# A selective-scan kernel: the decay of every fourth unit moved from PSUM to SBUF, and the spreads of two units issued as four row blocks

### What does this kernel compute?

```python
dt = softplus(einsum('blr,dr->bld', dt_r, dt_w) + dt_b)
A = -exp(A_log)
def step(h, inp):
    dt_t, x_t, B_t, C_t = inp
    da = exp(dt_t[..., None] * A)
    h = da * h + (dt_t * x_t)[..., None] * B_t[:, None, :]
    y = einsum('bdn,bn->bd', h, C_t)
    return (h, y)
...
```

### What was edited?

The decay of every unit now goes to SBUF, into `da` with the unit's number modulo three; ScalarE makes it one unit ahead for every unit, and its wait is for the unit three back. VectorE's scan in a fourth unit thus reads `da` and `dxb`. TensorE issues the spreads of units s and s + 1 together where s % 4 == 0, from the four blocks of 32 rows and into both slots of `ps_x`; where s % 4 == 2 it issues one unit's spread, as before.

```diff
-                            if not by_pool(s):
+                            if s % 2 == 0:
 
                                 wait(pe, h_ready, U - 1)
-                                for j in range(2):
-                                    row = 32 * (2 * (m % 2) + j)
-                                    ins = mm(ps_x[:, s % 2, j, :], xsel[row:row + 32, m // 2, :],
-                                             dtx[row:row + 32, tile, :], True, True)
-                                ins.then_inc(x_ready, 1)
+                                for v in (s, s + 1) if s % 4 == 0 else (s,):
+                                    for j in range(2):
+                                        row = 32 * (2 * (v % 2) + j)
+                                        ins = mm(ps_x[:, v % 2, j, :], xsel[row:row + 32, m // 2, :],
+                                                 dtx[row:row + 32, tile, :], True, True)
+                                    ins.then_inc(x_ready, 1)
...
-                    wait(act, h_ready, i * UN + sv - (1 if by_pool(sv) else NDA))
+                    wait(act, h_ready, i * UN + sv - (NDA - 1))
                     for j in range(2):
-                        at = ps_x[:, sv % 2, j, :] if by_pool(sv) else da[:, before(sv) % NDA, j, :]
-                        ins = nc.scalar.activation(at, dtb[:, sv % NDT, j, :], ACT.Exp,
+                        ins = nc.scalar.activation(da[:, sv % NDA, j, :], dtb[:, sv % NDT, j, :], ACT.Exp,
...
-                        if S and by_pool(s):
-                            decay(r, s)
-                        if S and s + 1 < UN and not by_pool(s + 1):
+                        if S and s + 1 < UN:
                             decay(r, s + 1)
...
+                            decay = da[:, s % NDA, :, :]
                             if by_pool(s):
-                                decay, bu = px, dxb[:, slot, :, :]
+                                bu = dxb[:, slot, :, :]
                                 wait(dve, u_pool, 2 * (r * UP + (s // 4 + 1)))
                             else:
-                                decay, bu = da[:, before(s) % NDA, :, :], px
+                                bu = px
                                 wait(dve, x_ready, done + 1)
```

### What does the profiler show before the change?

The page is one execution under the profiler, slowest core; times in us unless marked ns, Lnnn a source line. Parts: engine busy times, 40 slices in busy tenths (PEclk is TensorE's granted clock), DMA queues, the critical chain, the costliest instruction groups (busy, mean ns, idle before and its releaser), DMA issues. The chain is left out here.

```text
span 8932.9 us, 122160 instructions
## 1 busy us (share of the span) xinstructions
PE 8134.2 (91%) x30116; PEld 2887.5 (32%) x30116; DVE 7607.8 (85%) x9313; ACT 6009.5 (67%) x10074; POOL 6440.9 (72%) x3744
## 2 busy tenths in 40 slices
PE   2999999999999999999999999999969979979998
PEld 1222222222222222222222222222215545545554
DVE  4889899999999999999988999999867757758888
ACT  2777777777777777777776777767736645546666
POOL 0788888888888888888888888888865523333333
PEclk9999999999999999999999999999969989989999
DMA  6777777777777777777776777777758865556553
GB/s 146 186 187 190 191 198 192 196 196 197 200 189 201 200 192 193 199 198 192 195 197 185 200 193 198 197 194 197 192 143 194 187 183 148 148 129 142 121 126 92
DMA packets 869415, 1609.36 MB, mean 180 GB/s; under 512 B 81857, under 2 KB 247617, under 8 KB 858370
## 3 DMA queue, kind: packets, MB, share of 16 engines
q1 hardware_dynamic: 862594, 1530.05, 67.9%
q10 hardware_dynamic: 4608, 50.33, 1.3%
q0 software_dynamic: 1792, 25.17, 0.7%
HBM read 1345.18 MB, written 260.05 MB: 180 GB/s over the span
## 5 line engine op out<-in xcount | busy, mean ns | idle before, releaser
L789 POOL TENSOR_TENSOR p<-h,c_t 128x1024 f32<-128x1024 f32 x1536 | 3645.0, 2376 | 714.4 <-DVE h L753 693.4
L753 DVE TENSOR_TENSOR_SCAN h<-da,hst,ps_x 128x512 f32<-128x512 f32 x2304 | 2813.2, 1263 | 0.0
L745 DVE TENSOR_TENSOR ps_x<-ps_x,b_t 128x512 f32<-128x512 f32 x2304 | 1483.3, 689 | 458.6 <-PE ps_x L414 445.8
L414 PE MATMUL ps_pp<-xin,taps 96*128 96x512 f32 (+1 forms) x4608 | 1699.0, 608 | 29.0 <-ACT xin L702 29.0
L414 PE MATMUL ps_x<-dtx,xsel 32*128 32x512 f32 x4608 | 1407.0, 664 | 201.2 <-DVE h L753 201.2
L600 ACT ACTIVATE da<-dtb,a_neg 128x512 f32<-128x512 f32 x2304 | 1526.2, 711 | 69.6 <-issue 50.7
L789 POOL TENSOR_TENSOR dxb<-dxb,b_t 128x512 f32<-128x512 f32 x768 | 1019.5, 1327 | 152.3 <-DMA dxb<-dx_rows 151.7
L753 DVE TENSOR_TENSOR_SCAN h<-ps_x,hst,dxb 128x512 f32<-128x512 f32 x768 | 939.8, 1265 | 105.3 <-ACT ps_x L600 101.1
L414 PEld LDWEIGHTS ps_pp<-xin,taps 96*128 96x128 f32 (+1 forms) x4608 | 565.8, 162 | 1127.7 <-issue 1033.3
L414 PE MATMUL ps_pp<-xa,wm 128*128 128x512 f32 (+3 forms) x2048 | 752.9, 701 | 169.8 <-ACT zs L605 147.8
L414 PE MATMUL ps_y<-p,ysel 128*32 128x512 f32 x6144 | 864.1, 636 | 6.0 <-POOL p L789 6.0
(11 more groups left out here) (155 smaller groups left out, 12409.8 us busy)
## 6 DMA issues: line engine op xcount, KB each, us to landing
dtb<-dt_rows SPq DMA_DIRECT2D x3072, 256.0 KB, 5.2
dxb<-dx_rows SPq DMA_DIRECT2D x768, 256.0 KB, 4.7
dt_rows<-dt SPq DMA_DIRECT2D x192, 256.0 KB, 3.6
dx_rows<-dtx SPq DMA_DIRECT2D x192, 256.0 KB, 5.1
b_xt<-in_x SPq DMA_DIRECT2D x32, 1536.0 KB, 13.2
b_dl<-delta_chunks SPq DMA_DIRECT2D x32, 1536.0 KB, 17.8
spectrum<-b_fa SPq DMA_DIRECT2D x128, 384.0 KB, 6.1
b_at<-spectrum SPq DMA_DIRECT2D x64, 768.0 KB, 8.8
```

Source lines behind the costliest of these rows:

```text
L414: return nc.tensor.matmul(out, lhsT, rhs, start=start, stop=stop)
L745: nc.vector.tensor_tensor(bu[:, j, :], bu[:, j, :], b_t[:, par, b, :], ALU.mult)\
L753: ins = nc.vector.tensor_tensor_scan(h[:, s % NH, j, :], decay[:, j, :], bu[:, j, :], hst[:, 2 * s + j:2 * s + j + 1], ALU.mult, ALU.add)
L789: return nc.gpsimd.tensor_tensor(out, a, b, op)
```

### How long did it take before?

| what | before |
|---|---|
| median of 3 executions | 8970.54 us |
| lowest to highest | 8944.15 to 8987.23 us |
| the profiled execution, its own time | 8934.85 us |
| its span in the trace | 8932.9 us |
| TensorE busy (matmul) | 8134.2 us, 91% |
| VectorE busy | 7607.8 us, 85% |
| GpSimd busy | 6440.9 us, 72% |
| ScalarE busy | 6009.5 us, 67% |
| mean granted TensorE clock | 0.956 |

### Did it help?

New time over old: 1.0205, so slower.

The changed kernel takes 9147.05 us, median of 4 executions (9142.31 to 9157.68), beside 8964.14 us for the kernel before (8944.15 to 8987.23, 4 executions). The ratio is 1.0205, with a 95% interval of 1.0178 to 1.0232: the change makes the kernel 2% slower, by 183 us.

The account below looks back on a forecast made before the run. VectorE's program was taken to set the scan stage's pace. From 8970 us, less 350 of waits given back, plus 1090 of scans held by GpSimd, came about 9710; predicted 9700 us, 8 in 10 between 9300 and 10000.

Parts of the forecast that it names:

- The mechanism and the direction: Fourth-unit scans with both inputs in SBUF and GpSimd instructions reading SBUF exclude each other; slower by over 0.5%, chance 0.85.
- the size of the hold: Fourth-unit scans waiting for GpSimd's products: first 1.2 us, second 1.6, so 2.8 us for each of 384 units, 1090 us.
- on the path that sets the end: The scans' 1090 us of waits for GpSimd lie on VectorE's path and count in full towards the kernel's time.
- The gain of the rest: VectorE's waits for the decay and TensorE's spread: all of the first and over half of the second back, about 350 us.
- the decay's 112: VectorE's wait for the fourth unit's decay, 112 us over all 64 runs, expected back in full.
- the spread's 418: VectorE's wait for TensorE's spread, 418 us over all 64 runs, over half expected back.
- GpSimd's added time: GpSimd, held back as well, adds 15 us to its 85 in a run of 99, staying just below VectorE's new pace.
- The other side: Fourth-unit scans may not be held by GpSimd at all: only the 350 us count, about 8650 us; faster by over 0.5%, 0.12.

### Why was the prediction wrong?

The main cause of the measured outcome: the change moved the second of two large inputs of VectorE's scan in every fourth unit from PSUM to SBUF, and with both inputs there the scan and GpSimd's products shut each other out. The mean of these 768 scans went from 1265 to 2217 ns, 731 us in all (741 by the single records below, counted from 1.25 us), and with operations in their place that GpSimd doesn't hold the changed kernel took 8807.55 us instead of 9147.05. Leaving TensorE as before and moving only the decay, the kernel was 3.56% slower; with the scans' second input read from PSUM in that same kernel it was 0.55% slower.

- **The mechanism and the direction were right.** The prediction said that both inputs in SBUF would let GpSimd hold the scans, from the product dt * x, which took 655 ns at best and 1890 on average. By the Trainium skill, "SBUF — State Buffer", section "Who interferes with whom", a VectorE instruction with two SBUF inputs contends with a GpSimd one that reads SBUF and not with one that only writes it. The traces agree on both: 2217 ns beside reading products, 1418 ns when the largest of them was replaced by a fill.
- **The first step that failed was the size of the hold.** By the prediction "the first of a unit's two scans should wait 1.2 us", and the second 1.6: 2.8 us a unit, 1090 us in all. Where a first scan is held the wait is indeed 1.37 us, but only 168 of 384 are; the second waits 1.66 us in 308 of 384. That makes 1.93 us a unit and 741 us. The mean of dt * x was taken for a scan at another point of the program. GpSimd's product with C waits for the scan of the unit before, so that at the start of a fourth unit's first scan GpSimd has often run out of work: it was idle there in 208 of the 384 units, and none of those first scans was held. That product becomes ready just then and catches the second scan instead.
- **The second step that failed, of about the same weight, was taking the hold as time "on the path that sets the end"**, added in full to a gain worked out apart from it. Of the 741 us only about 340 reached the end (9147 less 8808; at most 424, since the operations put in the scans' place kept VectorE busy for 84 us more than free scans). In the profiled executions, the kernel with held scans has 8285.4 us of VectorE busy and 858.6 us idle, the one with unheld operations 7596.5 and 1211.0: 689 us more busy, 352 us less idle. Most of that is VectorE's wait for TensorE's spread, 383.7 us without holds and 84.1 with them. While VectorE is held, TensorE catches up with its spreads, and a wait that would have followed is paid already. The prediction let VectorE's program alone set the pace; between 1000 and 6000 us of the kernel before TensorE was busy for 4718 us and VectorE for 4556, so a part of any longer VectorE time only fills waits for the other engine.
- **The gain of the rest was put too high.** Forecast were 350 us (all of the decay's 112 and over half of the spread's 418). Without holds the rest of the change gained 1.74%, 156 us. In the trace of the changed kernel 466 us of idle time are gone, which looks like more than the forecast, but mostly since the holds cover it. The decay's part gave nothing by itself: with its move alone and unheld scans the kernel was 0.55% slower than before, the decay's 101 us of waits being replaced by 152 us more for TensorE's spread. The spreads issued together were what gained: with held scans 1.5 points, about 135 us, and with unheld ones 2.3 points, about 205 us (from 0.55% slower to 1.74% faster, the scans of the one being replaced by copies in the other).
- **GpSimd's added time was put too high as well**, at 15 us in each of the 64 runs through the stage: its busy time rose from 6440.9 to 6881.0 us, 6.9 us each. That it stays below VectorE's pace was right.
- **The sum.** 8970 - 350 + 1090 gave 9710 us. The measured sizes, 8964 - 156 + 340, give 9148 us, but only because both come from the one run at 8808 us. The forecast was 563 us too long: 349 from the size of the hold (1090 less 741) and about 400 from adding it in full (741 less 340), less 194 for the gain that was put too high (350 less 156); the rest is the start at 8970 in place of 8964. The two main errors pointed the same way, and the third hid a part of them.
- **The other side**, scans that GpSimd doesn't hold at all and a time of 8650 us, did not come about; the run nearest to it, with unheld operations, took 8808 us.

Two things stay open: why the wait for TensorE's spread grew by more than the decay's wait that went, and whether TensorE's granted clock took a part of the gain. Between 1000 and 6000 us it was 0.95 in the run with unheld operations and 0.97 in the kernel before; what that cost was not isolated.

### What carries over to other kernels?

Before a VectorE operand goes from PSUM to SBUF beside a busy GpSimd, look at whether the instruction will then have two large inputs in SBUF, and at any instruction of that kind already in the trace: a wide gap between its least and mean duration is the sign. Size the hold by what GpSimd has ready at that very point, not by its busy share. Then don't add the hold to the gains as if they were apart: on an engine that also waits for others, a longer instruction first uses up the waits behind it, so its cost and the gain from removing those waits are in part the same microseconds.

### What did the runs show of the hardware?

- A copy by `tensor_scalar` from SBUF to SBUF, float32 in, 128x511, took 389 ns at best and was held by GpSimd up to 2.58 us although it has one input. The same copy of 128x507 with the output in three rows of 169 took 642 to 678 ns and was never held; the trace has its input as one row of 507. By the Trainium skill, "VectorE: DVE Perf Modes", section "What auto-detection actually checks", the faster two-port mode wants the outermost dimensions of source and destination both even or equal. The two runs agree: 511 and 511 are equal, 507 and 3 are neither.
- In this kernel the waiting engines often took turns: GpSimd's product went ahead of VectorE's second scan in 308 of 384 units. In 189 of them the next GpSimd product was ready and then took 0.9 us longer, behind that scan; in the other 119 it was the product with C, which needs the scan's result anyway.
- A GpSimd fill of 128x1024 (950 ns), which reads nothing, held no scan: 305 scans with both inputs in SBUF began while one was running, and none was long.
- Four float32 matmuls from four different blocks of 32 rows into four PSUM banks took 1.14 us together, where two took 1.13.
